# Stores issued from GpSimd's queue in place of SyncE's, in a kernel of pairwise products

**Trace summary.** How to read it: one execution, slowest core, us unless ns; L and a number is a source line. 1 busy time by engine, 2 the same in 40 slices (tenths; PEclk the granted TensorE clock), 3 DMA queues, 4 the chain that set the end, 5 groups by cost and what they waited for, 6 DMA issues and landing times.

```text
span 1269.1 us, 2463 instructions
## 1 busy us (share of the span) xinstructions
DVE 895.8 (71%) x1107; ACT 32.4 (3%) x34; POOL 730.5 (58%) x1110
## 2 busy tenths in 40 slices
DVE  5776776776876866863776776776876866866862
ACT  1000000000000000000000000000000000000000
POOL 5665665665665665652565565665665665655651
DMA  9999999999999999999999999999999999999998
GB/s 407 436 431 423 449 428 425 449 427 425 450 425 425 451 423 431 447 413 430 429 425 445 429 425 423 453 423 425 444 433 423 427 449 425 427 425 449 423 427 362
DMA packets 10243, 545.42 MB, mean 430 GB/s; under 512 B 1136, under 2 KB 1136, under 8 KB 1136
## 3 DMA queue, kind: packets, MB, share of 16 engines
q1 hardware_dynamic: 9648, 534.78, 97.6%
q10 hardware_dynamic: 576, 10.49, 2.0%
HBM read 16.78 MB, written 528.48 MB: 430 GB/s over the span
## 4 chain that ended last, share of the span: by engine, by line
DMA 62%; DVE 36%; ACT 0%; issue 0%; DVEq 0%; ACTq 0%
DMA out_dram<-products 62%; DVE products L138 36%; DMA even_odd<-x_dram 0%; ACT even_twice L113 0%; ACT even_twice L114 0%; DVEq L77 0%; DVEq L147 0%; ACTq L125 0%
## 5 line engine op out<-in xcount | busy, mean ns | idle before, releaser
L138 DVE TENSOR_TENSOR products<-even_twice,even_odd 128x976 f32<-128x976 f32 (+18 forms) x1105 | 895.7, 886 | 347.9 <-DMA out_dram<-products 341.1
L163 POOL TENSOR_TENSOR products<-even_odd 128x112 f32<-128x112 f32 (+17 forms) x1105 | 730.1, 704 | 511.0 <-DMA out_dram<-products 506.0
L113 ACT COPY even_twice<-even_odd 128x992 f32<-128x992 f32 x16 | 15.8, 989 | 1058.3 <-DVE products L138 1051.4
L114 ACT COPY even_twice<-even_odd 128x1024 f32<-128x1024 f32 x16 | 16.1, 1009 | 0.0
L121 ACT ACT_TABLE_LOAD x1 | 1.3, 1283 | 2.7 <-issue 2.7
L141 DVE MEMSET even_twice<- 128x32 f32 x2 | 0.1, 85 | 0.8 <-PEq L215 0.8
L165 POOL MEMSET even_odd<- 128x8 f32 x1 | 0.1, 104 | 0.3 <-POOLq L215 0.3
L215 POOL MEMSET const-float32-0.0<- 128x1 f32 x1 | 0.1, 98 | 0.2 <-issue 0.2
L121 ACT COPY warm<-even_odd 128x8 f32<-128x8 f32 x1 | 0.2, 197 | 0.0
L215 POOL MEMSET const-bfloat16-1.0<- 128x1 bf16 x1 | 0.1, 101 | 0.0
L215 POOL MEMSET const-uint8-127<- 128x1 uint8 x1 | 0.1, 101 | 0.0
## 6 DMA issues: line engine op xcount, KB each, us to landing
out_dram<-products SPq DMA_DIRECT2D x63, 8064.0 KB, 24.2
even_odd<-x_dram ACTq DMA_DIRECT2D x3, 3072.0 KB, 22.3
out_dram<-products SPq DMA_DIRECT2D x1, 6048.0 KB, 24.7
even_odd<-x_dram SPq DMA_DIRECT2D x1, 5120.0 KB, 38.2
out_dram<-products SPq DMA_DIRECT2D x1, 2016.0 KB, 16.2
even_odd<-x_dram ACTq DMA_DIRECT2D x1, 1024.0 KB, 4.9
even_odd<-x_dram SPq DMA_DIRECT2D x1, 1024.0 KB, 26.3
```

The lines of the kernel that those rows point to most:

```text
L113: nc.scalar.copy(twice[:, :, 0:D - 1], even[:, :, 1:D]).then_inc(even_doubled, 1)
L114: nc.scalar.copy(twice[:, :, D - 1:W], even).then_inc(even_doubled, 1)
L138: return nc.vector.tensor_tensor(place(buffer, k, i, m), first, second, MULT)
L163: return nc.gpsimd.tensor_tensor(place(buffer, k, i, m), first, second, MULT)
```

**Timings so far.**

- median of 3 runs: 1271.08 us (1270.81 to 1271.37)
- profiled execution: time, span: 1270.89 us, 1269.1 us
- VectorE (DVE) busy: 895.8 us, 71%
- GpSimd (POOL) busy: 730.5 us, 58%
- ScalarE (ACT) busy: 32.4 us, 3%
- DMA, over the span: 545.42 MB at a mean of 430 GB/s
- SyncE's queue (q1), share of the 16 engines' span: 97.6%
- ScalarE's queue (q10), share of the 16 engines' span: 2.0%

**Task.**

```python
def reference(r_inputs):                      # (2048, 32, 64) float32
    F, D = 32, 64
    x = r_inputs.reshape(-1, F, D)
    xt = jnp.transpose(x, (0, 2, 1))
    had = jnp.einsum('bhd,bmd->bhmd', xt, xt).reshape(B, F, D, D)
    iu, ju = jnp.triu_indices(D, k=1)
    return had[:, :, iu, ju].reshape(B, -1)
```

**Patch.** The store moves from SyncE's program to the end of each unit in GpSimd's program, behind waits for both engines' parts of that unit. SyncE keeps the two late loads, issued when units 0 to 28 are computed, and the waits for the last stores.

```diff
@@ -162,6 +162,11 @@
                                  [[SLOTS * STRIDE + PAD, P], [0, k], [H + 1, m], [1, ROWS - i]])
                 return nc.gpsimd.tensor_tensor(place(buffer, k, i, m), first, second, MULT)
 
+            def store(t, fields, buffer):
+                f0, f1 = fields
+                nc.gpsimd.dma_start(out_tiles[t][:, f0 * PAIRS:f1 * PAIRS],
+                                    products[buffer][:, 0:(f1 - f0) * PAIRS]).then_inc(unit_stored[buffer], 16)
+
             nc.gpsimd.memset(even_odd[:, SLOTS * STRIDE:SLOTS * STRIDE + PAD], 0.0).then_inc(sbuf_pads_set, 1)
             pool.wait_ge(sbuf_pads_set, 1)
             for t in range(TILES):
@@ -178,26 +183,19 @@
                         if follows is not None:
                             pool.wait_ge(lower_computed, len(lower) * c + follows + 1)
                         multiply(t, fields, c % BUFFERS, i, m).then_inc(lower_computed, 1)
+                    pool.wait_ge(upper_computed, len(upper) * (c + 1))
+                    pool.wait_ge(lower_computed, len(lower) * (c + 1))
+                    store(t, fields, c % BUFFERS)
 
         @block.sync
         def _(sp):
-            def store(t, fields, buffer):
-                f0, f1 = fields
-                sp.dma_start(out_tiles[t][:, f0 * PAIRS:f1 * PAIRS],
-                             products[buffer][:, 0:(f1 - f0) * PAIRS]).then_inc(unit_stored[buffer], 16)
-
-            for t in range(TILES):
-                for n, fields in enumerate(first_plan if t == 0 else plan):
-                    c = first_unit(t) + n
-                    for u, (_, t1, before) in enumerate(LOADS):
-                        if c == before:
-
-                            sp.wait_ge(upper_computed, len(upper) * first_unit(t1 - SLOTS))
-                            sp.wait_ge(lower_computed, len(lower) * first_unit(t1 - SLOTS))
-                            load(sp, u)
-                    sp.wait_ge(upper_computed, len(upper) * (c + 1))
-                    sp.wait_ge(lower_computed, len(lower) * (c + 1))
-                    store(t, fields, c % BUFFERS)
+            for n, (_, t1, before) in enumerate(LOADS):
+                if before is not None:
+
+                    assert before >= first_unit(t1 - SLOTS)
+                    sp.wait_ge(upper_computed, len(upper) * before)
+                    sp.wait_ge(lower_computed, len(lower) * before)
+                    load(sp, n)
             total = first_unit(TILES)
             for b in range(BUFFERS):
                 sp.wait_ge(unit_stored[b], 16 * len(range(b, total, BUFFERS)))
```

**Effect.** Run time stayed within half a per cent, up by 0.39%.

| | before | after |
|---|---|---|
| median | 1270.93 us (1270.68 to 1271.37, 7 runs) | 1276.14 us (1274.71 to 1276.60, 7 runs) |
| ratio to before | | 1.0039, 95% interval 1.0027 to 1.0050 |
| profiled execution: time, span | 1270.89 us, 1269.1 us | 1276.27 us, 1274.4 us |

The change made the kernel 5.2 us slower by the medians; the ratio, which agrees with the means of the runs, makes it 5.0 us. The page of the kernel after: busy time, the DMA queues, one group of instructions, and three kinds of DMA issue (KB each, median us from issue to landing).

A forecast was written before the change was run, and what follows sets the result against it. The prediction took the kernel to be bound by its DMA engines, with the moved issue hidden behind the preceding store. Its sum was 1271 + 0 to 1 us; it forecast 1272 us, range 1268.5 to 1284 us.

The forecast's parts named there:

- The wait for VectorE and the issue are hidden behind the preceding store: Each unit's end on GpSimd: a wait of at most 2.6 us plus the issue fit its 7.79 us idle, adding nothing.
- The stores might run at a lower rate on GpSimd's queue: All stores in the steady part: 2% on 63 periods of 19.15 us gives 1295 us; no separate chance, slower overall 0.26.
- The sum of the transfers is unchanged: Two late loads, leaving the stores' queue: they share the engines with a store instead of preceding one, at no added time.
- The first and the last issue could add about 1 us: Run's start and end: only these two issues lack full hiding behind a preceding store, and could add about 1 us.
- within 2% of before: Whole kernel: the outcome of about the same time as before the change, given chance 0.62.

**Why the prediction was right on the stores and 4 us short.**

The main cause of the 5.2 us (1270.93 to 1276.14 us) is two edges of the program, and not the stores in its steady part. The end costs 2.4 us: with only the last store issued by SyncE again, the changed kernel took 1273.77 us. The late loads on a queue beside GpSimd's stores cost 2.0 us: with only these loads moved to GpSimd's queue, it took 1274.18 us. With both, and the other 64 stores still issued by GpSimd, it took 1271.47 us, 1.0004 of before with an interval that holds 1 (0.9995 to 1.0013). These are differences of medians; by the means of the runs the two costs are 2.5 and 1.7 us, and the changed kernel's own runs lie up to 1.9 us apart.

1. *The wait for VectorE and the issue are hidden behind the preceding store.* Right. GpSimd's new wait of 2.88 us (forecast: at most 2.6) and its issue of 0.59 us fit into the 7.79 us that it had waited before, with 4.18 us left. The issue comes 0.29 us after VectorE's end, and VectorE's wait for a store went from 5.17 to 5.01 us.

2. *The stores might run at a lower rate on GpSimd's queue; that was the rival, at 1295 us.* It did not come about. Fourteen stores into the run, unit 15 starts at 276.65 us against 276.63 us before, and with 64 of the stores and the late loads all on GpSimd's queue, the last store alone on SyncE's, the kernel took 1.0004 of before (0.9995 to 1.0013). The Trainium skill, "DMA: Bandwidth & Descriptors" (Latency and other measured facts), says that DMA engines 7 and 15 are usually slower and guesses at the rings of GpSimd's descriptors; the rows here don't number the engines, and the landing of whole stores shows no such loss.

3. *The sum of the transfers is unchanged, so moving the late loads to a queue of their own changes nothing.* This step failed, by 2.0 us. The bytes were the same, and the DMA share from 525 to 640 us was 0.99 in both kernels, but the loads and the stores now shared the engines from two queues. The 5120 KB load took 54.7 us to land, not 38.2 us, and the four units around it, from the start of unit 28 to the start of unit 32, took 95.4 us, not 91.9 us. A second queue as such does not cost that: with stores left on SyncE and the loads issued by ScalarE, the kernel took 1271.36 us, 1.0003 of before. There, too, the four units took 95.1 us, but the units behind them gave it all back. The reversed mix, loads from GpSimd beside SyncE's stores, took 1272.36 us, 1.3 us more than before (1.0011, 1.0002 to 1.0020). Holding the loads back some 5 us, so that they could no longer get ahead of a store, gained nothing (1276.91 us). So a loss was seen where two queues shared the engines and one of them was GpSimd's, whether it had the stores or the loads; loads from ScalarE beside GpSimd's stores were not run. Why the units behind don't give it back there stays open. One difference is in the traces: of the 32 units behind the loads, none took over 19.4 us from start to start with the loads on ScalarE, three took 19.7 us with GpSimd's loads beside SyncE's stores, and five took 19.7 to 20.0 us in the changed kernel. But the same five are as long in the kernel with the loads on the stores' own queue, which needed 705.2 us from unit 28 to unit 64 against 705.1 us before and 707.4 us after the change. So the long units are not shown to be the cause.

4. *The first and the last issue could add about 1 us.* The first added nothing that lasted: unit 2 started 2.1 us later than before (30.48 against 28.42 us), unit 3 only 0.04 us. The last store did add, but by another mechanism than its issue, and 2.4 us. GpSimd's closing DRAIN, a row at the end of its program, lasted 26.4 us in place of 0.6 us and ended 2.7 us after the last store had landed. SyncE, done at 1271.5 us, waited for it until 1274.4 us. Where SyncE issued only the last store, the DRAIN again ended 2.7 us past the landing of GpSimd's own last DMA, but some 14 us ahead of the end, and SyncE's wait was back at 0.2 us. Where GpSimd issued only the two late loads, which had landed long before, the DRAIN took 0.8 us. The prediction looked at the issue of the last store and not at how the program ends. The row with the price was not in the trace of before, where GpSimd issued no DMA.

The range of 1268.5 to 1284 us held the time, and the change stayed within 2% of before, which the prediction held likeliest. The forecast of 1272 us was 4 us low: of the terms of points 3 and 4 its sum had the loads at nothing and the last store at up to 1 us, for another reason. That the range reached over them is partly luck: the one way to a longer time that the prediction names is the lower rate, which did not come about.

**What to carry to other kernels.**

When a bound queue has slack, as here some 5 us per store, moving its issue to another engine can be free in the steady part, as it was here; look for the price at the edges: how the new issuing engine ends its program, and which other transfers lose their place in the queue. Let the last DMA to land be issued by an engine other than GpSimd, or let GpSimd's last DMA land more than the 2.7 us measured here before the end. And don't read a loss from one stretch alone: 3 us lost in a stretch can be given back behind it, as the loads on ScalarE's queue showed; only the whole run says so.

**What was not expected of the hardware.**

GpSimd's closing DRAIN ended 2.7 us after the landing of its own last DMA, in the change (1274.2 against 1271.5 us) and with the last store on SyncE (1257.5 against 1254.8 us); where its last DMA had landed in the middle of the run, the DRAIN took 0.8 us, and 0.6 us where it had issued none. GpSimd's issue of an 8064 KB store took 0.60 us of the engine, and the store landed 23.7 us after the issue, where SyncE's took 24.2 us. GpSimd's issue began 0.29 us after VectorE's end and SyncE's 0.02 us, so counted from VectorE's end the landings are only some 0.2 us apart. Loads on a second queue cost about 1 to 2 us where one of the two queues was GpSimd's (1272.36 us against 1271.06 us, and 1276.14 us against 1274.18 us), and nothing that shows between SyncE's and ScalarE's (1271.36 us against 1271.03 us).
